# Low-rank steps and weight transposes in later slots of an attention loop, and the last two tiles stored apart

### What is the reference?

```python
x = L0_attn_inputs                                  # (4, 1024, 128) float32
# attention, 16 heads of 8 channels, on xn = layernorm(x):
q, k, v = xn * rotation, xn * entangle, xn          # per head
x = x + softmax(q @ k.T / sqrt(8)) @ v
# feed-forward on xn = layernorm(x), 128 -> 512 -> 128:
h = bitlinear(xn, w_fc) + gate * (xn @ v.T @ fast_b.T @ u.T)   # rank 16
r = maximum(h, 0.0)
x = x + bitlinear(r * r, w_proj)
# bitlinear(x, w): scale = clip(mean|w| by row, 1e-5); x @ (clip(round(w / scale), -1, 1) * scale).T
```

### Which lines change?

The four low-rank steps go from units 7, 9, 11, 13 to 9, 11, 15, 19, and the transposes of the two weights from 17 and 25 to 25 and 29. The store of tiles 2 and 3, one transfer from SyncE, becomes two: tile 2 from SyncE as soon as its rows are written, and tile 3 from ScalarE's queue.

```diff
-LOW_RANK_AT = [7, 9, 11, 13]
+LOW_RANK_AT = [9, 11, 15, 19]
...
-W_AT = [17, 25]
+W_AT = [25, 29]
...
+        def store_rows(engine, tiles, done):
+            engine.dma_start(out.rearrange("(p t) c -> p t c", p=P)[:, tiles, :], y[:, tiles, :]).then_inc(done, 16)
...
-            for i in range(QN):
-                sp.wait_ge(s_y[i], 1)
-                tiles = slice(QT_TILES * i, QT_TILES * (i + 1))
-                sp.dma_start(out.rearrange("(p t) c -> p t c", p=P)[:, tiles, :], y[:, tiles, :]).then_inc(s_out[i], 16)
-            for i in range(QN):
-                sp.wait_ge(s_out[i], 16)
+            sp.wait_ge(s_y[0], 1)
+            store_rows(sp, slice(0, QT_TILES), s_out[0])
+            sp.wait_ge(s_y[1], 1)
+            store_rows(sp, slice(QT_TILES, QT_TILES + 1), s_out[1])
+            sp.wait_ge(s_out[0], 16)
+            sp.wait_ge(s_out[1], 32)
...
                 nc.scalar.activation(projected[:, t, :], late_p[t], ACT.Copy,
                                      scale=finv[:, t:t + 1]).then_inc(s_scaled, 1)
+            act.wait_ge(s_y[1], 2)
+            store_rows(act, slice(QT_TILES + 1, OT), s_out[1])
...
             for t in range(QT_TILES):
-                last = last_output(t)
-            last.then_inc(s_y[1], 1)
+                last_output(t).then_inc(s_y[1], 1)
```

### What did one profiled run look like?

The page is one execution under the profiler, slowest core; times in us unless marked ns, Lnnn a source line. Parts: engine busy times, 40 slices in busy tenths (PEclk is TensorE's granted clock), DMA queues, the critical chain, the costliest instruction groups (busy, mean ns, idle before and its releaser), DMA issues.

```text
span 86.4 us, 1719 instructions; the slowest of 8 cores (85.4 to 86.4 us)
## 1 busy us (share of the span) xinstructions
PE 77.3 (90%) x688; PEld 29.8 (35%) x688; DVE 40.7 (47%) x124; ACT 70.9 (82%) x84; POOL 20.5 (24%) x40
## 2 busy tenths in 40 slices
PE   2998894699999989999999998898899989999970
PEld 1332332222323233221331311312255344568960
DVE  4368899999699300004119300020365054548450
ACT  4946714999999999999998999999999999607630
POOL 5919203000556999940000000000000000000030
PEclk9999999999999999999999999999999999999998
DMA  0719000006889697400000000000000000000003
GB/s 0 232 21 261 0 0 11 0 8 72 144 152 169 158 133 198 77 0 4 0 8 0 0 0 0 0 0 0 0 8 0 0 8 0 0 0 0 0 0 121
DMA packets 4138, 3.85 MB, mean 45 GB/s; under 512 B 1424, under 2 KB 2976, under 8 KB 4128
## 3 DMA queue, kind: packets, MB, share of 16 engines
q1 hardware_dynamic: 3984, 3.45, 19.8%
q10 hardware_dynamic: 144, 0.26, 0.9%
HBM read 1.09 MB, written 0.26 MB: 16 GB/s over the span
## 4 chain that ended last, share of the span: by engine, by line
PE 47%; ACT 38%; DMA 5%; DVE 4%; issue 2%; DVEq 0%; ACTq 0%
ACT E L456 36%; PE psum L605 18%; PE psum L522 9%; PE psum L585 7%; DMA X<-in_x 5%; PE psum L657 4%; PE psum L660 4%; ACT XN L444 2%; DVE bn L781 2%; PE psum L635 1%; PE psum L653 1%; DVE XT L861 1%; ACT squares L449 1%; PE psum L621 1%; PE psum L629 1%
## 5 line engine op out<-in xcount | busy, mean ns | idle before, releaser
L456 ACT ACTIVATE E<-psum 128x1024 f32<-128x1024 f32 (+2 forms) x64 | 57.8, 1025 | 0.9 <-PE psum L585 0.4
L605 PE MATMUL psum<-E,V 128*32 128x256 f32 (+1 forms) x376 | 34.0, 464 | 0.0
L585 PE MATMUL psum<-QT,KT 64*128 64x512 bf16 (+1 forms) x128 | 14.7, 327 | 1.7 <-ACT E L456 1.7
L605 PEld LDWEIGHTS psum<-E,V 128*32 128x32 f32 x376 | 9.0, 108 | 14.2 <-issue 8.6
L428 POOL TENSOR_TENSOR y<-projected,X 128x256 f32<-128x256 f32 x1 | 0.7, 724 | 45.3 <-ACT projected L474 45.3
L585 PEld LDWEIGHTS psum<-QT,KT 64*128 64x128 bf16 x128 | 4.3, 94 | 19.7 <-ACT E L456 19.4
L522 PE MATMUL psum<-Q_with_shift,K 32*128 32x512 f32 x56 | 8.0, 639 | 1.4 <-ACT E L456 1.2
L483 PE MATMUL psum<-warm 128*128 128x512 bf16 x19 | 7.5, 556 | 1.5 <-DVE warm L773 1.5
L989 DVE COPY o_sb<-psum 128x256 f32<-128x256 f32 (+1 forms) x3 | 1.5, 513 | 9.0 <-PE psum L605 9.0
L1021 DVE COPY uT<-psum 16x512 f32<-16x512 f32 x1 | 0.7, 679 | 9.9 <-PE psum L629 9.9
L406 POOL COPY V<-XN 128x128 f32<-128x128 f32 (+1 forms) x6 | 2.0, 371 | 12.7 <-DVE QS L910 8.9
(11 more groups left out here) (122 smaller groups left out, 79.0 us busy)
## 6 DMA issues: line engine op xcount, KB each, us to landing
KT<-KS SPq DMA_DIRECT2D x6, 256.0 KB, 4.5
QT<-QS SPq DMA_DIRECT2D x6, 128.0 KB, 3.9
X<-in_x ACTq DMA_DIRECT2D x1, 256.0 KB, 4.4
X<-in_x SPq DMA_DIRECT2D x1, 256.0 KB, 4.2
w_fc<-in_L_ffn_w_fc SPq DMA_DIRECT2D x1, 256.0 KB, 4.2
w_proj<-in_L_ffn_w_proj SPq DMA_DIRECT2D x1, 256.0 KB, 4.4
out<-y SPq DMA_DIRECT2D x2, 128.0 KB, 1.8
u_sb<-in_L_ffn_u SPq DMA_DIRECT2D x1, 32.0 KB, 5.1
```

What stands on the lines that cost most here:

```text
L456: nc.scalar.activation(E[:, at:at + banks, :].rearrange("p k n -> p (k n)"), psum[:, HALF * first:HALF * (first + banks)], ACT.Exp, bias=s ...
L585: last = nc.tensor.matmul(bank(unit_bank(n) + bk)[:, width * i:width * (i + 1)], KT[rows, x, P * jt:P * (jt + 1)], QT[rows, x, P * tiles[0 ...
L605: last = nc.tensor.matmul(o_bank[VW * h:VW * (h + 1), columns], V[:, jt, HG * g + h, :], E[:, at, width * i + of_unit.start:width * i + of ...
```

### How fast was the old version?

| what | value |
|---|---|
| time, median of 3 | 88.14 us (87.95 to 89.15) |
| the profiled execution | 88.08 us; span of its slowest core 86.4 us, of all cores 85.4 to 86.4 us |
| TensorE busy (matmuls) | 77.3 us, 90% |
| ScalarE busy | 70.9 us, 82%; 57.8 us of it in the 64 exponentials of L456 |
| VectorE, GpSimd busy | 40.7 us, 20.5 us |
| granted TensorE clock | 0.996 on the slowest core, 1.000 on the others |
| chain that ended last | PE 47%, ACT 38%, DMA 5%, DVE 4% of the span |
| last stores, `out<-y` | 2, of 128 KB each, median 1.8 us from issue to landing |

### What did the forecast say?

The prediction took ScalarE's exponentials to bound most of the loop, then a chain through TensorE, VectorE's last rows and the store. It summed 88.14 - 0.42 - 0.05 = 87.67 us, predicting 87.7 us, range 87.3 to 88.2 us.

### Did it help?

New time over old: 0.9951, so close to no change.

The changed kernel takes 87.98 us (median of 16 runs, 87.77 to 88.09), the kernel before 88.47 us beside it (16 runs). The ratio is 0.9951, 95% interval 0.9932 to 0.9971: 0.43 us less, between 0.26 and 0.60 us. The profiled execution took 87.94 us, its slowest core's span is 86.2 us. In some runs one core's TensorE was granted about half clock in the head of the kernel (0.52 in the stretch from 9 to 12 us in one profiled execution, span of that core 87.3 us), in code that is the same in all kernels here, which makes medians uncertain by tenths of a microsecond.

The account below looks back on a forecast made before the run.

Parts of the forecast that it names:

- Both stalls go: In the loop: ScalarE's two waits for score matmuls, 0.19 and 0.23 us, should vanish, giving -0.42 us.
- the free pairs ahead of the first step: In the loop: slot pairs without a low-rank step, put before the first such step, each giving back 0.31 us of lead.
- Each of the four steps costs 0.33 us: TensorE in the loop: a pair with a low-rank step takes 2.17 us against ScalarE's 1.84 us, costing 0.33 us of lead.
- The worth of a stall: ScalarE in the loop: the two stalls were booked at their idle times, 0.19 and 0.23 us, together 0.42 us.
- The transposes of the weights come when the lead is whole: TensorE in the loop: transposes at units 25 and 29 keep a free pair between them and come with full lead.
- the gain passes whole to the end: From loop to kernel end: all 0.42 us arrives, since ScalarE has no further gap up to the last exponential.
- The store gives 0.05 us: At the kernel's end: half of the last store's bytes move some 0.2 us ahead, giving -0.05 us.
- Smaller pieces: At the final stores: pieces of 512 bytes instead of 1,024, named as working against the -0.05 us; no separate size given.
- the way to the other side: At the end: three stores in flight, two in 512-byte pieces, land 0.5 us later and eat the 0.42 us, for 88.2 us.

### Why was the prediction right, and which of its steps were wrong?

**What made the gain.** ScalarE's exponentials set the pace, and before the change they stood still twice for scores that TensorE was late with. With the slots moved and the store as before, the stretch from the first exponential to the relu behind the loop fell from 63.56 to 63.31 us; with the store split and the slots as before it stayed at 63.55 us. With the weights' transposes moved and all else as before it grew to 63.85 us. So the moved low-rank steps are the cause of the gain, and in the kernel with all parts the stretch is 63.28 us.

**Both stalls go: right.** The prediction read from TensorE's timeline that a pair of slots with a low-rank step takes 2.17 us, one without 1.53 us, and that ScalarE needs 1.84 us, so four steps in a row use up TensorE's lead. With the four in a row but later (units 9, 11, 13, 15, weights at 23 and 27), both stalls come back (0.16 and 0.23 us, stretch 63.54 us). With them spaced but from unit 7 on (7, 9, 13, 17), there is none (62.99 us). The prediction also named the free pairs ahead of the first step; more of them than before are not needed.

**Each of the four steps costs 0.33 us: wrong for two of them.** In the kernel before, TensorE's rows of the first two steps are these:

```profile
37.63 0.61 PE L585 MATMUL psum<-QT,KT 64*128 64x512 bf16 x4
38.17 0.60 PE L629 MATMUL psum<-ident,u_sb 128*16 128x128 f32 x4
...
39.70 0.61 PE L585 MATMUL psum<-QT,KT 64*128 64x512 bf16 x4
40.23 0.39 PE L632 MATMUL psum<-v_sb,fast_b_transposed 16*16 16x128 f32 x2
...
41.55 0.60 PE L585 MATMUL psum<-QT,KT 64*128 64x512 bf16 x4
```

Their pairs take 2.07 and 1.85 us, so they cost 0.23 and 0.01 us of lead; only the last two steps cost 0.33 us. That is why the changed kernel can keep the first two next to each other, at 9 and 11: it is the last two that had to be set apart.

**The worth of a stall: too small.** The prediction took the idle times, 0.19 + 0.23 = 0.42 us. The stretches of kernels with no, one, two and three stalls are 63.02, 63.28, 63.56 and 63.85 us, so a stall costs 0.26 to 0.29 us and the two were worth 0.54 us. The profile counts idle time from the end of the last exponential, but those that queue overlap: in the kernel before they begin at 41.06, 41.98 and 42.90 us with 1.07 us each, and across the first stall the next begins at 44.15 us. From start to start that is 1.25 us in place of 0.92 us: 0.33 us lost where the row shows 0.19 us. The saving is less than twice 0.33 us, for short waits come in their place: in the changed kernel two exponentials start at 46.64 and 47.67 us, 1.03 us apart, with no idle time between them. The Trainium skill, page "ScalarE: Activation LUTs", section "What ACT_TABLE_LOAD costs", says that back-to-back ACTIVATEs overlap by about 93 ns; this trace agrees right behind a stall, where exponentials of 1.02 us start 0.92 us apart (0.10 us); ahead of one the overlap is larger, 1.07 - 0.92 = 0.15 us, and the measured value decides.

**The transposes of the weights come when the lead is whole, and the gain passes whole to the end: wrong.** Of the steps that failed this one cost most, 0.26 us. The prediction saw the free pair between units 25 and 29, but did not follow the transposes at 29 on to unit 33. There TensorE transposes the attention outputs and has to wait for a copy of 0.69 us by VectorE. In the kernel before it came to unit 33 with time to spare (it waited 0.23 us for ScalarE just ahead); now it comes late, waits 0.27 us for the copy, the pair takes 2.46 us in place of 2.18 us, and ScalarE stalls 0.21 us near 64 us. With the weights at 25 and 29 alone and the rest as before, the stretch grew to 63.85 us, by 0.29 us. With them at 23 and 27 the stall was gone and the stretch 63.02 us. So the loop gave 0.54 us and took 0.26 us back: 0.28 us net, where 0.42 us was forecast.

**The store gives 0.05 us: wrong in sign.** The last store can be issued no earlier than the last row, as the prediction said, and it is: 0.03 us behind it both times. But from the relu behind the loop to the end the changed kernel needs 8.73 us against 8.70 us before (means of eight cores), and over all kernels the five with the split store need 8.76 us on average, the three with the old one 8.71 us. The bytes of the end move in 432 packets in place of 288 and are through 1.45 us behind the last row, not 1.40 us. The early start is more than used up. Smaller pieces were named as a counterweight, and the lower rate (at most 318 against 389 GB/s in the second half, with the DMA engines as busy) fits them; no run kept the pieces and dropped the second queue, so which of the two it is was not shown. The 0.5 us of the way to the other side was far too much. The Trainium skill, page "DMA: Bandwidth & Descriptors", section "Issuing engines are not separate DMA queues", says that transfers of different issuing engines run on the same 16 DMA engines and interleave; this trace agrees: in the 2 us around the end SyncE's queue takes 31.4% of the time of those 16 engines and ScalarE's 11.5%, and while the second half moves they are 0.9 busy or more.

**The total.** 87.7 us was forecast with a range of 87.3 to 88.2 us, 0.47 us less than the 88.14 us measured for the kernel before at that time; measured were 87.98 us against 88.47 us, 0.43 us less (0.26 to 0.60). The closeness is partly luck: the two stalls were worth 0.12 us more than booked, and the weights and the store took some 0.3 us back that was not booked. Traces show 0.28 us less in the loop and 0.03 us more at the end, 0.25 us together, just under the interval. Averaged over all eight cores and runs, in place of the slowest core, the spans are 0.31 us shorter (85.76 us in 16 runs, 86.08 us in 24 of the kernel before). The rest of the measured difference stays open: by the traces it lies ahead of the first exponential, where the change touches nothing and where the start of a core varies by a microsecond in any kernel. That it is chance was not shown.

### What carries over to other kernels?

Where a fast engine feeds a slower one through a few buffers, extra work fits into the slots by its spacing: here one extra of 0.33 us over the pace passed with a wait of about 0.1 us, and a free pair must follow it before the next. Read the cost of each piece from its own row: of four steps that looked alike, two cost 0.33 us and the others 0.23 and 0.01 us. When work is moved, follow the lead on to the next costly slot behind its new place, above all to one that waits for a third engine. Ask of each half of a change alone: here the spaced low-rank steps gave 0.54 us, and late weights and the split store took over half of it back.

### What did the runs show of the hardware?

- Idle times understate a stall of ScalarE. Exponentials of 128 x 1024 last 1.07 us but start 0.92 us apart when the next is ready; a gap shown as 0.19 us is 0.33 us of delay from start to start, and a delay of 0.11 us (starts 1.03 us apart) shows no idle at all.
- A store of 64 KB lands as late as one of 128 KB: 1.7 to 1.8 us from issue in both kernels, so cutting the last store in two does not bring the end nearer.
